# Splitting the expert weights into bf16 halves in a pass of its own, through DRAM

## The diff under test

Right after the barrier that ends the Q stage, GpSimd's queue gets 864 jobs, ahead of that queue's part in the barrier at the end of attention. A job loads 128x512 f32 of expert weights, makes the two halves and stores both to DRAM. In the expert stage SyncE loads the halves from there, in pieces of 128x512, and GpSimd has no part in that stage. The f32 buffers there are gone, and a weight buffer is free again when the matmuls that read it have ended, for w2 too.

```diff
@@ -194,6 +194,10 @@
     s_h1_lo = dram_tmp("s_h1_lo", [ND, 128, TOWN], BF16)
     s_q_hi = dram_tmp("s_q_hi", [H, 128, TOWN], BF16)
     s_q_lo = dram_tmp("s_q_lo", [H, 128, TOWN], BF16)
+    s_w13_hi = dram_tmp("s_w13_hi", [2 * NE + 2, FH // 128, 4, 128, 512], BF16)
+    s_w13_lo = dram_tmp("s_w13_lo", [2 * NE + 2, FH // 128, 4, 128, 512], BF16)
+    s_w2_hi = dram_tmp("s_w2_hi", [NE + 1, ND, 2, 128, 512], BF16)
+    s_w2_lo = dram_tmp("s_w2_lo", [NE + 1, ND, 2, 128, 512], BF16)
 
     p = Plan(nc, st)
 
@@ -691,6 +695,35 @@
     y_hi = sb("y_hi", [128, H * TOWN], BF16, stBO)
     y_lo = sb("y_lo", [128, H * TOWN], BF16, stBO)
 
+    tok_presplit = None
+    if stage >= 4:
+        pre_ld = [sb(f"preld{i}", [128, 512], F32, stBO) for i in range(2)]
+        pre_hi = [sb(f"prehi{i}", [128, 512], BF16, stBO) for i in range(2)]
+        pre_lo = [sb(f"prelo{i}", [128, 512], BF16, stBO) for i in range(2)]
+        jobs = []
+        for idx in range(2 * NE + 2):
+            for ft in range(FH // 128):
+                for q_ in range(4):
+                    jobs.append((w13_t[idx, ft][:, q_ * 512:(q_ + 1) * 512],
+                                 s_w13_hi[idx, ft, q_], s_w13_lo[idx, ft, q_]))
+        for idx in range(NE + 1):
+            for dc in range(ND):
+                for hf_ in range(2):
+                    jobs.append((w2_t[idx, dc][:, hf_ * 512:(hf_ + 1) * 512],
+                                 s_w2_hi[idx, dc, hf_], s_w2_lo[idx, dc, hf_]))
+        pre_free = [None, None]
+        for i, (srcap, dsth, dstl) in enumerate(jobs):
+            sl_ = i % 2
+            p.wait("gpsimd", pre_free[sl_])
+            tok_l = p.dma("gpsimd", pre_ld[sl_][:], srcap)
+            p.wait("gpsimd", tok_l)
+            p.g(lambda e, sl_=sl_: e.tensor_copy(pre_hi[sl_][:], pre_ld[sl_][:]))
+            p.g(lambda e, sl_=sl_: e.tensor_tensor(pre_lo[sl_][:], pre_ld[sl_][:],
+                                                   pre_hi[sl_][:], OP.subtract))
+            p.dma("gpsimd", dsth, pre_hi[sl_][:])
+            tok_presplit = p.dma("gpsimd", dstl, pre_lo[sl_][:])
+            pre_free[sl_] = tok_presplit
+
     if stage >= 4:
         stB = ExitStack()
         qb_hi = [sb(f"qbh{i}", [128, TOWN], BF16, stB) for i in range(2)]
@@ -1005,10 +1038,8 @@
         fnd = sb("g_fnd", [128, 4], F32, stF)
         mrow = sb("g_mrow", [128, 4], F32, stF)
         m_rows = sb("m_rows", [1, NE * 512], F32, stF)
-        w13_ld = [sb(f"w13ld{i}", [128, ND * 128], F32, stF) for i in range(2)]
         w13_hi = [sb(f"w13hi{i}", [128, ND * 128], BF16, stF) for i in range(2)]
         w13_lo = [sb(f"w13lo{i}", [128, ND * 128], BF16, stF) for i in range(2)]
-        w2_ld = [sb(f"w2ld{i}", [128, 8 * 128], F32, stF) for i in range(2)]
         w2s_hi = [sb(f"w2s_hi{i}", [128, 8 * 128], BF16, stF) for i in range(2)]
         w2s_lo = [sb(f"w2s_lo{i}", [128, 8 * 128], BF16, stF) for i in range(2)]
         g_hi = sb("g_hi", [128, 8 * 512], BF16, stF)
@@ -1020,11 +1051,25 @@
 
         def load_w13(e_, ft, which, slot):
             idx = (2 * e_ + which) if e_ < NE else (16 + which)
-            return p.dma("sync", w13_ld[slot][:], w13_t[idx, ft], ch=("d0", "d1")[slot])
+            c = ("d0", "d1")[slot]
+            tk = None
+            for q_ in range(4):
+                p.dma("sync", w13_hi[slot][:, q_ * 512:(q_ + 1) * 512],
+                      s_w13_hi[idx, ft, q_], ch=c)
+                tk = p.dma("sync", w13_lo[slot][:, q_ * 512:(q_ + 1) * 512],
+                           s_w13_lo[idx, ft, q_], ch=c)
+            return tk
 
         def load_w2(e_, dc, slot):
             idx = e_ if e_ < NE else NE
-            return p.dma("sync", w2_ld[slot][:], w2_t[idx, dc], ch=("d2", "d3")[slot])
+            c = ("d2", "d3")[slot]
+            tk = None
+            for hf_ in range(2):
+                p.dma("sync", w2s_hi[slot][:, hf_ * 512:(hf_ + 1) * 512],
+                      s_w2_hi[idx, dc, hf_], ch=c)
+                tk = p.dma("sync", w2s_lo[slot][:, hf_ * 512:(hf_ + 1) * 512],
+                           s_w2_lo[idx, dc, hf_], ch=c)
+            return tk
 
         def ecol(buf, e_):
             return buf[:].rearrange("p (t e) -> p t e", e=NE)[:, :, e_:e_ + 1]
@@ -1036,6 +1081,7 @@
         gfb = sb("gfb", [128, 4], F32, stF)
         gtmp = sb("gtmp", [128, 4 * NE], F32, stF)
 
+        p.wait("sync", tok_presplit)
         w13_free = [None, None]
         w2_free = [None, None]
         hbank_free = [None, None]
@@ -1204,14 +1250,7 @@
                         slot = which
                         p.wait("sync", w13_free[slot])
                         tok_w = load_w13(e_, ft, which, slot)
-                        p.wait("gpsimd", tok_w)
-                        p.wait("gpsimd", w13_free[slot])
-                        p.g(lambda e, slot=slot: e.tensor_copy(w13_hi[slot][:], w13_ld[slot][:]))
-                        p.g(lambda e, slot=slot: e.tensor_tensor(w13_lo[slot][:],
-                                                                 w13_ld[slot][:],
-                                                                 w13_hi[slot][:], OP.subtract))
-                        tok_v = p.pub("gpsimd")
-                        p.wait("tensor", tok_v)
+                        p.wait("tensor", tok_w)
                         if which == 0:
                             p.wait("tensor", hbank_free[ft % 2])
                         pj = (PA, PB)[ft % 2] if which == 0 else (PC, PD)[ft % 2]
@@ -1256,7 +1295,6 @@
                     hbank_free[ft % 2] = tok_v
                     p.wait("scalar", tok_v)
                 w2_tok = [None, None]
-                w2spl_free = [None, None]
                 p.wait("tensor", hbank_free[0])
                 p.wait("tensor", hbank_free[1])
                 p.wait("sync", w2_free[0])
@@ -1267,14 +1305,7 @@
                         ns = (dc + 1) % 2
                         p.wait("sync", w2_free[ns])
                         w2_tok[ns] = load_w2(e_, dc + 1, ns)
-                    p.wait("gpsimd", w2_tok[slot])
-                    p.wait("gpsimd", w2spl_free[slot])
-                    p.g(lambda e, slot=slot: e.tensor_copy(w2s_hi[slot][:], w2_ld[slot][:]))
-                    p.g(lambda e, slot=slot: e.tensor_tensor(w2s_lo[slot][:], w2_ld[slot][:],
-                                                             w2s_hi[slot][:], OP.subtract))
-                    tok_v = p.pub("gpsimd")
-                    w2_free[slot] = tok_v
-                    p.wait("tensor", tok_v)
+                    p.wait("tensor", w2_tok[slot])
                     p.wait("tensor", rbank_free[dc % 2])
                     pj = (PE_, PF)[dc % 2]
                     for fc in range(8):
@@ -1285,7 +1316,7 @@
                               g_lo[:, fc * 512:(fc + 1) * 512],
                               start=(fc == 0), stop=(fc == 7))
                     tok_t = p.tpub()
-                    w2spl_free[slot] = tok_t
+                    w2_free[slot] = tok_t
                     p.wait("vector", tok_t)
                     dst = dc * TOWN + xoff
                     p.v(lambda e, dc=dc, pj=pj: e.tensor_scalar(af[:], pj[:, 0:512],
```

## What the kernel has to compute

```python
for k in range(TOP_K):
    xs = xf * top_scores[:, k][:, None]
    h1 = jnp.einsum('td,ehd->teh', xs, w1)
    h3 = jnp.einsum('td,ehd->teh', xs, w3)
    h = jax.nn.silu(h1) * h3
    onehot = jax.nn.one_hot(sel_idx[:, k], NUM_EXPERTS, dtype=h.dtype)
    routed = routed + jnp.einsum('teh,te,edh->td', h, onehot, w2)
shared = jax.nn.silu(xf @ ws1.T) * (xf @ ws3.T) @ ws2.T
out = (shared + routed).reshape(bs, slen, dim)
```

## Where the time went without the edit

| what | value |
|---|---|
| time of two runs | 15593.5 and 16968.2 us |
| time of the profiled execution | 15617.8 us |
| its span, slowest core | 15616.3 us |
| PE busy | 10894.6 us (70%) |
| DVE busy | 3962.2 us (25%) |
| POOL busy | 3584.3 us (23%) |
| granted TensorE clock, slowest core | 0.836 |

### Its profile

The page is one execution under the profiler, slowest core; times in us unless marked ns, Lnnn a source line. Parts: engine busy times, 40 slices in busy tenths (PEclk is TensorE's granted clock), DMA queues, the critical chain, the costliest instruction groups (busy, mean ns, idle before and its releaser), DMA issues.

```text
span 15616.3 us, 140422 instructions; the slowest of 8 cores (15499.7 to 15616.3 us)
## 1 busy us (share of the span) xinstructions
PE 10894.6 (70%) x50473; PEld 4834.0 (31%) x50473; DVE 3962.2 (25%) x6220; ACT 884.1 (6%) x1222; POOL 3584.3 (23%) x2228
## 2 busy tenths in 40 slices
PE   8005777777777788655555556479989986899898
PEld 1001222222322233333333333133333332333333
DVE  0003222222222211344444441221121223212111
ACT  0000000000000000122222220000000000000000
POOL 0440001101001010000000001135555543555555
PEclk9557888888878899877777778689999998999999
DMA  8441212212222222100000001112222221222222
GB/s 258 136 134 62 82 70 86 84 67 84 74 76 85 74 97 87 54 25 25 25 25 25 25 18 56 58 68 89 87 87 89 88 77 57 86 92 89 84 89 103
DMA packets 341077, 1200.75 MB, mean 77 GB/s; under 512 B 49328, under 2 KB 65840, under 8 KB 287152
## 3 DMA queue, kind: packets, MB, share of 16 engines
q1 hardware_dynamic: 286128, 1040.72, 19.6%
q0 software_dynamic: 51968, 142.67, 2.3%
q10 hardware_dynamic: 2304, 8.39, 0.1%
HBM read 1040.59 MB, written 150.99 MB: 76 GB/s over the span
## 4 chain that ended last, share of the span: by engine, by line
issue 29%; PEld 20%; DVE 15%; PEldq 13%; DMA 8%; POOLq 7%; ACT 2%; DVEq 1%; PE 1%; SPq 1%; POOL 1%; ACTq 0%
PEldq L111 12%; POOLq L61 7%; PEld PA L87 6%; PEld PB L87 5%; DMA w13ld<-w_t 4%; PEld PF L87 3%; PEld PE L87 3%; DMA s_w_lo<-wspll 2%; DVE mxc L773 2%; ACT scpn L779 2%; DVE ptl L810 2%; DVE pth L808 2%; SPq L75 1%; PEldq L125 1%; DVEq L53 1%
## 5 line engine op out<-in xcount | busy, mean ns | idle before, releaser
L1210 POOL TENSOR_TENSOR w13lo<-w13ld,w13hi 128x2048 bf16<-128x2048 f32 x288 | 1175.5, 4082 | 42.4 <-issue 1.5
L87 PE MATMUL PA<-h1hi,kvwh 128*128 128x512 bf16 x2048 | 863.2, 421 | 237.7 <-DVEq L111 215.0
L87 PE MATMUL PG<-xs_hi,ones_m 128*1 128x512 bf16 x128 | 68.9, 538 | 1367.2 <-DVEq L111 1367.2
L87 PE MATMUL PB<-h1hi,kvwh 128*128 128x512 bf16 x2048 | 857.6, 419 | 223.1 <-DVEq L111 201.0
L1209 POOL CAST w13hi<-w13ld 128x2048 bf16<-128x2048 f32 x288 | 546.0, 1896 | 2028.6 <-DMA w13ld<-w_t 2016.2
L103 PE MATMUL PC<-ident,scpn 128*128 128x128 f32 x1280 | 290.1, 370 | 860.2 <-ACTq L111 814.1
L87 PE MATMUL PA<-h1lo,kvwh 128*128 128x512 bf16 x2048 | 859.3, 420 | 0.0
L87 PE MATMUL PA<-h1hi,kvwl 128*128 128x512 bf16 x2048 | 855.3, 418 | 0.0
L87 PE MATMUL PB<-h1lo,kvwh 128*128 128x512 bf16 x2048 | 855.1, 418 | 0.0
L87 PE MATMUL PB<-h1hi,kvwl 128*128 128x512 bf16 x2048 | 851.2, 416 | 0.0
L926 POOL CAST ow_hi<-owld 128x2048 bf16<-128x2048 f32 x16 | 30.4, 1901 | 3049.0 <-DMA owld<-wout_t 3049.0
(11 more groups left out here) (282 smaller groups left out, 20477.9 us busy)
## 6 DMA issues: line engine op xcount, KB each, us to landing
w13ld<-w_t SPq DMA_DIRECT2D x288, 1024.0 KB, 4.9
w2ld<-w_t SPq DMA_DIRECT2D x288, 512.0 KB, 3.4
kvwh<-s_w_hi SPq DMA_DIRECT2D x256, 512.0 KB, 3.5
kvwl<-s_w_lo SPq DMA_DIRECT2D x256, 512.0 KB, 4.6
wmld<-wmod_d SPq DMA_DIRECT2D x384, 256.0 KB, 5.9
wld<-wqkv_t SPq DMA_DIRECT2D x48, 1024.0 KB, 6.7
xbuf<-xT SPq DMA_DIRECT2D x128, 256.0 KB, 6.0
s_w_hi<-wsplh POOLq DMA_DIRECT2D x48, 512.0 KB, 7.5
```

The source lines that it names most:

```text
L87: e.matmul(o, l, r, start=st_, stop=sp))
L1210: p.g(lambda e, slot=slot: e.tensor_tensor(w13_lo[slot][:], w13_ld[slot][:], w13_hi[slot][:], OP.subtract))
```

## Timing with the edit

Slower: a run takes 32.6% more time than it did.

| | before | after |
|---|---|---|
| median | 16522.7 us (10 runs) | 21429.9 us (12 runs) |
| lowest to highest | 15569.2 to 16968.2 us | 20520.2 to 21870.4 us |
| span of the profiled execution, slowest core | 15616.3 us | 20816.5 us |
| span of core 0 in it | 15561.7 us | 20474.6 us |
| PE busy, slowest core | 10894.6 us (70%) | 11031.3 us (53%) |

The kernel is slower: the ratio is 1.3265, with a 95% interval of 1.2852 to 1.3679. In most executions of both kernels some cores were granted a lower TensorE clock for part of the time, so the ratio uses only the executions without that (15569.2 and 15593.5 us before, 20520.2 and 20818.1 us after), while the medians hold all of them.

The account below looks back on a forecast made before the run. The barrier ending attention was to wait for 864 serial GpSimd jobs, 7170 us against attention's 3038 us: 15618 + 4130 - 250, about 19500 us, range 18500 to 21000 us.

Parts of the forecast that it names:

- Every wait on the one channel waits for all that was issued, so the two buffers do not overlap: GpSimd's jobs in attention: each loads 256 KB, casts, subtracts, stores two 128 KB halves and waits for them before the next load.
- A job takes 8.3 us: GpSimd's split: load 2.9, cast 0.48, subtraction 1.01, first store's issue 0.55, store 2.2, drains and semaphores 1.2 us; 864 take 7170 us.
- Attention takes 3038 us, behind which the jobs can hide: Attention stage, first head's load to output projection's first load: 3038 us with GpSimd idle, so 7170 - 3038 = 4130 us are added.
- The expert stage gives back some 250 us: Expert stage: TensorE's waits for GpSimd's split go, 161 us and those of the smaller groups; load volume stays the same.
- The sum starts from the profiled 15618 us: Whole kernel: the profiled time before, 15618 us, plus 4130 us added in attention, minus 250 us from experts, about 19500 us.
- The strongest way to the other side: Jobs overlap and hide under attention at 3.5 us each, kernel 15370 us; chance 0.02 faster by over 2%, 0.02 within 2%.

## Afterwards

### Why the prediction was right in its direction and wrong in its size

The change made the kernel slower because 864 jobs on GpSimd, each a load, a cast, a subtraction and two stores with nothing overlapped, took 9.38 us each, 8107 us in all, while the barrier after attention waited for them; attention alone needs 3046 us. On core 0 that added 5061 us; the expert stage gave 210 us back. The attention stage took 3051 us with 6 of the jobs, about 3100 us with 288 and 8107 us with all 864.

- **Every wait on the one channel waits for all that was issued, so the two buffers do not overlap.** Right, and shown: with the wait for the stores alone taken away, by channels of their own for loads and stores, the stage fell from 8107 to 6512 us.
- **A job takes 8.3 us.** This step failed, and it is the term that was mis-sized: a job took 9.38 us. The load was taken at 2.9 us, between a store of 128 KB and a load of 512 KB that another engine issued; from its issue to the cast it took 3.37 us. The cast and the subtraction were scaled by columns from a quarter of 1.90 and 4.05 us, 1.49 us together; they took 0.61 and 1.15 us, 1.76 together, as a part of the time does not shrink with the columns. The second store, from its issue to the next load's, took 2.74 us, not 2.2: it landed in 2.1 us, and the next issue came 0.56 us after the landing. The gaps were 0.96 us, not 1.2. These four come to +0.47, +0.27, +0.54 and -0.24 us, 1.04 us a job and 900 us in 864 of them (rounding 8.34 us to 8.3 made it 937). For the stage I had 7170 us, and it took 8107.
- **Attention takes 3038 us, behind which the jobs can hide.** Right: 3046 us before the change on core 0, and with 288 of the jobs beside it about 50 us more than with 6, part of which may be the lower clock of that execution (0.67 against 0.72 in attention).
- **The expert stage gives back some 250 us.** Near in size, 210 us, but partly by luck. The prediction took 161 us from TensorE's two largest waits for the split and put the smaller ones on top. The rows that it read this from start at 9800 us, while the output projection still ran on that core (the expert stage began at 9993.5 us), and that stage's own waits for GpSimd are in them. From 9950 us on the same core has:

```profile
PE PB L87 <- POOLq L111: 60.1, 57, 3.0
...
PE PA L87 <- POOLq L111: 48.0, 45, 3.6
...
PE PD L87 <- POOLq L111: 26.9, 51, 2.3
PE PC L87 <- POOLq L111: 22.6, 41, 1.6
```

All four together are 158 us there and 161 us on core 0, so no more than that could come back from the split. The rest came from a term that the prediction did not have: TensorE's waits ahead of its small matmuls into PG fell from 268 to 201 us, as VectorE's work in this stage became faster without GpSimd beside it.
- **The sum starts from the profiled 15618 us.** This step failed too, and with the length of a job it took the time out of the range. With the measured terms the sum gives 15618 + 5061 - 210 = 20469 us, core 0's span was 20475 us, and both lie within 18500 to 21000 us. (That they agree to 6 us is luck: 15618 us is 56 us above core 0's span before, and core 0 reached attention 61 us later after the change.) But the measured time is the median, and that of before was 16523 us over ten runs, 905 us above the profiled execution; the two runs known when I predicted, 15594 and 16968 us, said as much. After it was 21430 us. Each miss alone would have left the forecast inside, at about 20430 us with the measured jobs or 20400 us with the median as the start; both together are over the 21000 us. The difference between the profile's cores shows what is in it: these are windows of core 2 and then core 0 after, over the first half of the expert stage, with the granted clock third from the end.

```profile
15018.00:17900.00 2882.00, 2521.97 (x9700) 1020.57 (x9894) 529.77 (x850) 56.84 (x90) 1.25 (x2) 0.81 0.25 76
...
15018.00:17900.00 2882.00, 2422.99 (x10805) 1031.78 (x10802) 648.17 (x1040) 72.47 (x114) 0.57 (x1) 0.92 0.27 83
```

Core 2 has 9894 weight loads where core 0 has 10802 (second count of the row), at a clock of 0.81 of full speed against 0.92, and its expert stage took 5747 us against 5420. Why a core is granted less was not tested. The medians' difference, 4907 us, is that of core 0 in the profiles, 4913 us, so this moved the time and not the effect.

- **The strongest way to the other side was that the jobs overlap and take 3.5 us.** It did not come, and could not by better waits alone: with both DMA waits gone and semaphores in place of the drains, a job took 4.29 us and the stage 3703 us, still 657 us more than attention. What is left is GpSimd's own time. With 210 us back from the expert stage, that version would by an estimate from these two numbers still be some 450 us slower than the kernel before.

### What to carry to other kernels

Work moved to an idle engine is free only while its whole chain, DMA latencies included, is shorter than what it hides behind; count jobs times length and compare it with that stage, ahead of the barrier that will wait for both. Two buffers on one channel, where every wait means all that was issued, are one buffer. Small pieces multiply the fixed parts: here 5 of the 9.4 us of a job were spent waiting for DMAs of 128 and 256 KB. And start a forecast from the same figure that it will be held against: the one profiled execution was 905 us below the median.

### What the runs showed of the hardware that was not expected

A drain (an instruction that the kernel puts behind every operation of GpSimd, so that it has ended before the next one starts) also waited for the DMAs that GpSimd had issued. Where a DMA was issued ahead of a drained operation, the gap behind the operation was 2.75 us in the mean (after the cast, with a load and two stores in flight), 1.64 us (after the cast, with the two stores) and 2.12 us (after the subtraction, with a load), against 0.40 us after the cast and 0.56 us after the subtraction with nothing in flight. In 856 of 864 jobs the first of these gaps ended 0.26 us after the last landing, to within 0.01 us. With a semaphore in place of the drains the gap after the cast was 0.15 us, with the load and the stores still in flight, and the stage fell from 5813 to 3703 us. Issuing a load early ahead of a drain therefore hid little of it.

GpSimd's split slowed VectorE in the expert stage. The copy of a mask row, by tile, on core 0 before, and then in the kernel after (ns min/median/max):

```profile
L1191 DVE COPY bcpad<-m_rows x16: 414/3955/3957, 10166.2 to 14970.5; 1x512 f32<-1x512 f32 x16
```

```profile
L1237 DVE COPY bcpad<-m_rows x16: 414/415/416, 15275.1 to 19902.6; 1x512 f32<-1x512 f32 x16
```

A copy of 0.4 us took 3.96 us in 14 of 16 cases, and TensorE waited for it. Each of the 14 started 0.6 to 0.7 us after a subtraction of GpSimd (4.08 us in the mean) had started and ended 0.28 us after that had ended; beside the two of 0.41 us GpSimd did nothing. The sum of two SBUF tensors (x<-x,af) took 972 ns in the mean before and 693 after. VectorE's busy time in the stage fell from 1238 to 1094 us for the same 1790 operations, and was 1094 us with 6 jobs too. The Trainium skill ("SBUF — State Buffer", section "SBUF: two separate sides") says that VectorE, in a two-port mode or with two inputs in SBUF, and GpSimd share a pair of ports as an exclusive lock, which whoever starts first holds for its whole instruction. The rows agree: a short copy waited out a long subtraction. That this lock is the mechanism was not tested by itself.
